# Another order of the stages in an eight-core transform, delta-net and ternary-FFN kernel

**Trace summary.** The page is one execution under the profiler, slowest core; times in us unless marked ns, Lnnn a source line. Parts: engine busy times, 40 slices in busy tenths (PEclk is TensorE's granted clock), DMA queues, the critical chain, the costliest instruction groups (busy, mean ns, idle before and its releaser), DMA issues.

```text
span 578.1 us, 12488 instructions; the slowest of 8 cores (568.2 to 578.1 us)
## 1 busy us (share of the span) xinstructions
PE 471.7 (82%) x4788; PEld 356.6 (62%) x4788; DVE 332.9 (58%) x855; ACT 295.8 (51%) x821; POOL 232.6 (40%) x310
## 2 busy tenths in 40 slices
PE   0446565564379699999899999999999999999996
PEld 0335444443258587887577976688776777566662
DVE  1423632225267525565476988888836676578674
ACT  1035444135237533466356776476745666556773
POOL 2122441225120342007443077662355565366664
PEclk9955555555599899999898999999999999999999
DMA  8999999998699999688520012100000000100100
GB/s 235 326 336 334 331 335 338 333 334 267 202 323 327 322 298 338 219 298 298 182 79 1 2 24 69 39 1 1 2 2 1 37 1 1 38 2 0 38 2 36
DMA packets 19899, 91.78 MB, mean 159 GB/s; under 512 B 3776, under 2 KB 6208, under 8 KB 11520
## 3 DMA queue, kind: packets, MB, share of 16 engines
q1 hardware_dynamic: 14640, 74.73, 38.6%
q0 software_dynamic: 4240, 13.90, 7.5%
q10 hardware_dynamic: 960, 2.36, 1.4%
HBM read 86.78 MB, written 4.19 MB: 157 GB/s over the span
## 4 chain that ended last, share of the span: by engine, by line
PE 53%; DMA 20%; DVE 11%; issue 7%; ACT 5%; POOL 4%; SPq 1%; DVEq 0%; ACTq 0%; POOLq 0%
DMA table<-in_table 20%; PE bank L529 12%; PE bank L724 10%; PE bank L238 9%; PE bank L738 6%; PE bank L553 3%; PE bank L631 2%; PE bank L563 2%; DVE ch_k L1149 2%; PE bank L676 1%; DVE acc_u L1245 1%; PE bank L664 1%; POOL acc_u L1343 1%; DVE ch_v L1149 1%; PE bank L674 1%
## 5 line engine op out<-in xcount | busy, mean ns | idle before, releaser
L238 PE MATMUL bank<-table,x_scaled 128*32 128x128 f32 x2048 | 96.4, 345 | 57.5 <-DMA table<-in_table 39.6
L238 PEld LDWEIGHTS bank<-table,x_scaled 128*32 128x32 f32 x2048 | 74.3, 137 | 74.2 <-issue 72.8
L1354 POOL DMA_DIRECT2D w_raw<-in_w_all x49 | 27.4, 559 | 149.4 <-DVE w_below L1032 100.1
L1343 POOL TENSOR_TENSOR acc_g<-acc_g 128x256 f32<-128x256 f32 x44 | 37.1, 843 | 64.1 <-DVE acc_g L1245 63.9
L724 PE MATMUL bank<-yt_hi,w_ternary 128*128 128x256 f16 x264 | 60.2, 274 | 0.9 <-DVE ch_v L1149 0.8
L724 PE MATMUL bank<-yt_lo,w_ternary 128*128 128x256 f16 x264 | 60.0, 274 | 0.0
L246 ACT ACTIVATE z_stage<-bank 128x512 f32<-128x512 f32 x32 | 19.1, 596 | 76.4 <-PE bank L238 76.4
L1245 DVE SCALAR_TENSOR_TENSOR acc_g<-bank,w_scale,acc_g 128x256 f32<-128x256 f32 x88 | 38.5, 478 | 32.6 <-ACT acc_g L946 32.6
L529 PE MATMUL bank<-xt_hi,wa_hi 128*128 128x256 f16 x192 | 52.4, 273 | 0.0
L529 PE MATMUL bank<-xt_hi,wa_lo 128*128 128x256 f16 x192 | 52.3, 272 | 0.0
L529 PE MATMUL bank<-xt_lo,wa_hi 128*128 128x256 f16 x192 | 52.3, 272 | 0.0
(11 more groups left out here) (210 smaller groups left out, 1156.4 us busy)
## 6 DMA issues: line engine op xcount, KB each, us to landing
table<-in_table SPq DMA_DIRECT2D x64, 1024.0 KB, 9.4
w_raw<-in_w_all POOLq DMA_DIRECT2D x53, 256.0 KB, 7.6
x_in<-in_x SPq DMA_DIRECT2D x1, 2056.0 KB, 11.8
out<-h SPq DMA_DIRECT2D x8, 256.0 KB, 2.1
z<-z_stage SPq DMA_DIRECT2D x112, 16.0 KB
z_tok<-z ACTq DMA_DIRECT2D x3, 512.0 KB, 4.5
dft_sb<-in_dft SPq DMA_DIRECT2D x1, 512.0 KB, 22.4
w_tok<-z ACTq DMA_DIRECT2D x1, 512.0 KB, 7.5
```

Source lines behind the costliest of these rows:

```text
L238: mm = self.nc.tensor.matmul(out, flat[:, j, m * R:m * R + GROUP], table[:, i, j, :], start=(j == 0 and m > 0), stop=(j == J - 1), tile_po ...
L1343: nc.gpsimd.tensor_tensor(first, first, second, ALU.add).then_inc(sems[f"{kind}_sum"], 1)
L1354: pool.dma_start(raw_of(kind, i), w_all[A_PIECES + i if kind == "m" else i]).then_inc(raw_loaded[n % RAW_RING], 16)
```

**Old kernel.**

| | before |
|---|---|
| median of 3 runs (lowest to highest) | 579.35 us (577.96 to 580.77) |
| the profiled execution, its own time | 579.93 us |
| its span on the slowest core (8 cores: 568.2 to 578.1) | 578.1 us |
| busy in the span: TensorE matmul / VectorE / ScalarE / GpSimd | 471.7 / 332.9 / 295.8 / 232.6 us |
| read from HBM | 86.78 MB |
| mean granted TensorE clock of that core | 0.879 |

**Task.**

```python
# tokenizer: spherical-harmonic synthesis; x is (32, 256, 257, 2)
coeff = complex(x[..., 0], x[..., 1]) * sqrt_eig
h = irfft(einsum('nlm,mlk->nkm', coeff, pct), n=512, norm='forward')   # (32, 256, 512)
# gated delta net, one head of 512, T = 256
q, k, v = (silu(causal_dwconv(ln @ w.T, conv)) for ...)   # ln = layernorm(h), 4 taps
beta = sigmoid(ln @ b_w.T); g = -exp(A_log) * softplus(ln @ a_w.T + dt_bias)
q = l2norm(q) * 512 ** -0.5; k = l2norm(k)
# per token: S = S * exp(g); S += k (v - k S) * beta; o = q S
h = h + (rmsnorm(o) * o_norm_w * silu(ln @ g_w.T)) @ o_w.T
# feed-forward, weights rounded to {-1, 0, 1} * mean|w| per group of 128, FFN_DIM = 1408
h = h + (silu(layernorm(h) @ Wg.T) * (layernorm(h) @ Wu.T)) @ Wd.T
```

**Patch.** Only the list `ORDER` changes; the stages and their code are the same, as many of each. Counted from the list: unit 1's return (`z.1`) stands behind table step 43 instead of 37; the number of steps between the two returns is 11 instead of 5. The first Gram matrix (`kk.0`) stands behind step 40 instead of 42, and `dft0.1` behind 43 instead of 46. `setup` comes first. Ahead of unit 0's return there are 32 table steps and 29 weight pieces in both lists; behind step 22 and ahead of that return, 17 pieces instead of 13. The list ends `F F E d d d d` instead of `F d E d d`.

```diff
@@ -57,19 +57,19 @@
 
 
 ORDER = """
-L m L L setup m L m L L L m L L m m m L m L L m m L L L m m m L L L L m L m m L L L L m L L m L a L L m m a m L a a L a L a a a
-z.0 a dft0.0 a dft1.0 nx.0 L m a L xt.0 a L k0.0 ba.0 L k1.0 L a z.1 sk.0 bb.0 q0.0 q1.0 a L decay.0 sq.0 L v0.0 L v1.0 L ss.0 L a
-sv.0 kk.0 L a vt.0 norm.0 gk.0 qk.0 L gate1.0 t0.0 gq.0 L ct1.0 L tct1.0 lb.0 a dft0.1 ct2.0 L a tct2.0 a dft1.1 ct3.0 L nx.1 L
-cr.0 gate0.0 tct3.0 xt.1 ct4.0 L k0.1 tct4.0 ba.1 L k1.1 ct5.0 bb.1 q0.1 tct5.0 L q1.1 sk.1 sq.1 L L v0.1 ct6.0 L decay.1 tct6.0
-cr.1 v1.1 w0.0 w1.0 L a oa.0 o.0 L ss.1 og.0 L qk.1 kk.1 ot.0 norm.1 gq.1 L lb.1 gk.1 m L sv.1 h0.0 L L t0.1 h1.0 ln.0 m L vt.1
-ct1.1 L ny.0 gate0.1 tct1.1 yt.0 ct2.1 z.2 m gate1.1 tct2.1 m dft0.2 dft1.2 ct3.1 tct3.1 F nx.2 ct4.1 tct4.1 xt.2 F ct5.1 ba.2
-k0.2 k1.2 sk.2 tct5.1 bb.2 q0.2 q1.2 ct6.1 decay.2 tct6.1 v0.2 F v1.2 w0.1 w1.1 m o.1 kk.2 sq.2 oa.1 qk.2 sv.2 og.1 ss.2 m d
-norm.2 z.3 gq.2 gk.2 gate0.2 F m lb.2 dft0.3 d ot.1 m vt.2 r.2 h0.1 d t0.2 m h1.1 ct1.2 F tct1.2 ln.1 dft1.3 gate1.2 ct2.2 F
-tct2.2 nx.3 F d ct3.2 xt.3 F tct3.2 d m ba.3 k0.3 bb.3 ct4.2 m k1.3 tct4.2 q0.3 q1.3 d decay.3 v0.3 ct5.2 sk.3 d tct5.2 F sq.3
-ny.1 ct6.2 v1.3 tct6.2 d m F w0.2 w1.2 m ss.3 sv.3 F o.2 oa.2 kk.3 lb.3 qk.3 norm.3 d gate1.3 gk.3 og.2 gq.3 ot.2 yt.1 gate0.3 F
-h0.2 d t0.3 F d F h1.2 ct1.3 F vt.3 tct1.3 d ct2.3 F ln.2 d tct2.3 F d ny.2 ct3.3 d F tct3.3 d F d F ct4.3 d F tct4.3 F yt.2 ct5.3
-d r.3 tct5.3 F d ct6.3 F d tct6.3 d w1.3 w0.3 F o.3 oa.3 og.3 F d d ot.3 F h0.3 F d F h1.3 d ln.3 F ny.3 d F d F d F yt.3 d d F F
-d d F d F d F d F F d d F F d F d d F d E d d
+setup m m L L L a m a m L L L m L L L L L L L m m m L L L L L m L L m L L L m m L m m m L L m m L L m m a L a m L a a L a L a a
+z.0 a dft0.0 dft1.0 L L nx.0 a xt.0 m m k0.0 L a ba.0 a L k1.0 a L L bb.0 q0.0 q1.0 L sq.0 v0.0 L sk.0 decay.0 v1.0 kk.0 ss.0 L a
+L a sv.0 qk.0 norm.0 gk.0 L z.1 vt.0 gate1.0 gq.0 t0.0 dft0.1 L lb.0 ct1.0 L tct1.0 a dft1.1 L nx.1 ct2.0 L tct2.0 gate0.0 ct3.0 L
+tct3.0 xt.1 ct4.0 L tct4.0 k0.1 ct5.0 L ba.1 L k1.1 cr.0 a sk.1 q0.1 L L q1.1 tct5.0 L a sq.1 v0.1 ct6.0 L tct6.0 L bb.1 v1.1 w0.0
+w1.0 oa.0 og.0 ss.1 o.0 L L kk.1 sv.1 L a ot.0 decay.1 lb.1 qk.1 norm.1 gq.1 cr.1 gk.1 L L m h0.0 L t0.1 h1.0 m ct1.1 vt.1 L L
+ln.0 ny.0 gate0.1 tct1.1 yt.0 ct2.1 z.2 m gate1.1 m tct2.1 dft0.2 dft1.2 ct3.1 tct3.1 nx.2 F ct4.1 tct4.1 xt.2 F ct5.1 ba.2 k0.2
+k1.2 sk.2 bb.2 tct5.1 q0.2 q1.2 ct6.1 decay.2 tct6.1 v0.2 F v1.2 w0.1 w1.1 m oa.1 o.1 sq.2 ss.2 m z.3 og.1 d kk.2 sv.2 qk.2 norm.2
+gq.2 gate0.2 lb.2 gk.2 ot.1 m F dft0.3 d m r.2 vt.2 h0.1 d t0.2 m h1.1 ct1.2 ln.1 F tct1.2 dft1.3 gate1.2 ct2.2 F nx.3 tct2.2 F d
+ct3.2 xt.3 F tct3.2 ba.3 k0.3 k1.3 bb.3 ct4.2 m d m tct4.2 q0.3 q1.3 decay.3 v0.3 d ct5.2 sk.3 d tct5.2 F ct6.2 v1.3 sq.3 tct6.2 m
+d F w0.2 ny.1 w1.2 ss.3 m o.2 oa.2 sv.3 kk.3 norm.3 lb.3 qk.3 gk.3 og.2 gq.3 F vt.3 ot.2 d yt.1 gate0.3 F h0.2 d t0.3 d ct1.3 F
+tct1.3 h1.2 F gate1.3 d ct2.3 ln.2 F tct2.3 F d F d ct3.3 F tct3.3 d F ny.2 d ct4.3 d F F tct4.3 d F yt.2 ct5.3 d r.3 F tct5.3 d F
+ct6.3 d tct6.3 d F w1.3 w0.3 F oa.3 d o.3 og.3 d F d ot.3 F h0.3 F d F h1.3 ln.3 d F d ny.3 F d F yt.3 d d F d F F d F d F d F d F
+d d F F d d F F E d d d d
 """
```

**After the run.** The edit cost 0.88% of the run time.

The new order is slower: 584.93 us (median of 20 runs, lowest 581.13) against 579.27 us (median of 20, lowest 577.71); the ratio is 1.0088, 95% interval 1.0072 to 1.0103, or 5.1 us more. The medians themselves differ by 5.7 us; the ratios compare only executions in the faster of the chip's two states, and a difference called "by the ratio" goes by them. The profiled execution took 583.1 us, its span on the slowest core 581.1 us.

What follows compares the result with a forecast made beforehand. The prediction took table transfers as the bound up to about 275 us, then a nearly always busy TensorE. It summed 579.35 - 3.3 - 1.1 + 1 = 575.95 us, predicting 576.0 us, range 568.5 to 583.5 us.

Steps and rivals of the forecast that it cites:

- Both orders have all 32 first steps and 29 weight pieces ahead of the return ..., so it stays.: Wait for unit 0's return, the largest idle stretch, 11.79 us: nothing fills it in either order, so it was taken as unchanged.
- The way to a slower kernel named beside the forecast: Before unit 0's return: 17 weight pieces, not 13, behind step 22 delay it about 8 us; 584 us; slower by over 0.5%: 0.23.
- The gain from the first Gram matrix, 3.3 us: At 195 to 205 us: the Gram matrix, moved ahead of table steps 41 and 42, fills TensorE's idle time, saving 3.3 us.
- from the first key product, 1.1 us: At 168.77 us: the first key product no longer stands behind the table step that runs there, saving 1.1 us.
- The hole of 3.3 us: From 195 to 205 us of the old order: TensorE busy for 6.74 of 10 us, so 3.3 us idle, taken as gain.
- cost no new wait: Behind the Gram matrix: the two steps pushed back add no wait, as TensorE is saturated and transfers have room (share 0.55).
- The later request of unit 1's return, 1 us against: Unit 1's return, 7.5 us to land, is read only a few jobs after its later request: estimated 1 us lost.
- The part behind the last table step: From the last table step to the end: the order was said to change little there; no term in the sum.

**Why the prediction was wrong.**

The prediction was 576.0 us, faster; the measured time is 584.93 us, 5.1 us slower by the ratio.

**Main cause.** The first stages of the new list hold up the table transfers between 20 and 60 us, in a part of the kernel that is bound by them: a core moves 287 and 307 GB/s in the two stretches of 20 us (means of 8 cores), against 326 and 337 GB/s in the old order and 327 and 336 GB/s with these stages spread as in the old list. Nothing makes it up before unit 0's return. The old order with only the part ahead of unit 0's return taken from the new one took 587.26 us, 7.1 us more than before by the ratio (4.0 to 10.3); the new order with its first 24 entries spread as in the old one took 581.08 us, 3.8 us less than the new order by the medians and 3.1 us by the ratios. The mechanism was read off three engines: ScalarE's list begins with setup, so it stands until the constants land at 30 us; then six weight pieces, against two before, stand ahead of table step 4 in a ring of 4 buffers, and so ahead of its copy of the second step pair's result. Its copies of the first two pairs' results come 8 to 10 us late; SyncE stores those copies ahead of its next table requests, so the requests are late too (14.6 us of waiting for copies up to 100 us, against 2.6 us). By 140 us a core had moved 43.79 instead of 45.23 MB. At the 0.335 MB per us of a full stretch that is 4.3 us, of the 5.2 us by which unit 0's return came later on the mean.

**The step that failed: "Both orders have all 32 first steps and 29 weight pieces ahead of the return ..., so it stays."** The prediction took the time up to unit 0's return as the same in both orders, because as many stages stand ahead of it, and put nothing for it into the sum. The wait itself stayed (12.79 against 11.79 us), but it began 8.6 us later on the slowest core. On the mean of the cores the return came 5.2 us later (158.8 against 153.6 us). Equal counts are equal bytes, and they take equal time only where the transfers never pause. The new order paused them.

**The way to a slower kernel named beside the forecast** said that weight pieces, each 7.6 us to land through four buffers, would hold back the table steps, so that the return comes 8 us later and the kernel takes 584 us. The time came true, and so did the kind of mechanism (the latest core's return was 8.1 us later), but not its place, so that the number agreed is in part luck: the delay was put on the 17 instead of 13 pieces behind step 22. With the start spread as in the old list, those 17 pieces were still there, and the return came at 154.9 us, 1.3 us behind the old order. The larger part was the move of setup to the first place together with the pieces packed behind the third step. The prediction said that the new order puts fewer pieces into the early steps; up to step 22 that is so, but ahead of step 4 there are six instead of two, and it never followed these first stages on ScalarE and SyncE.

**The gain from the first Gram matrix, 3.3 us, and from the first key product, 1.1 us.** Both stages did start sooner, but most of that was no gain. With only the part of the list behind the return changed, and counted from the return (means of 8 cores), the first key product started 1.3 us sooner and the Gram matrix 3.4 us (4.7 us in the new order); two table steps of about 1 us each on TensorE, which used to run ahead of the Gram matrix, make up about 2 of these. The sum counted two things wrongly:

- The hole of 3.3 us was that of one core. From 195 to 205 us of the old order TensorE is idle for 1.8 us on the mean of the 8 cores (0 to 3.3). The waits for tables between the return and the last step did fall, from 6.7 to 4.2 us on the mean, but other waits grew: all of TensorE's idle time there fell only from 11.4 to 10.1 us.
- Work put off was taken for time saved. Unit 1's inverse transform started 4.7 us sooner, but it stands behind 43 table steps instead of 46; only 0.7 of the 4.7 us was idle time less, and the other 4.0 us were work of TensorE still to be done behind it. At the last step pair's copy 1.1 us were left (2.8 us in the new order, where the return was late), and 0.9 us were lost behind it.

With only that part of the list changed the kernel took 579.27 us, a ratio of 0.9987 (0.9958 to 1.0016): all of it together was worth 0.75 us by the ratio (2.4 us gained to 0.9 us lost), not 3.4 us. The claim that the steps pushed back "cost no new wait" fits 235 to 245 us, where TensorE stayed busy for 10.00 of 10 us.

**The later request of unit 1's return, 1 us against.** TensorE waited for it 0.4 us on the mean in the new order, and not at all on its slowest core, so there the term was too large. With only the part behind the return changed the mean was 0.9 us, but uneven: 0 on four cores and 3.4 us on one, which was the slowest.

**The part behind the last table step** was left out of the sum. From the last copy of a step pair to the end it takes 290.5 or 290.6 us on the mean in all five kernels that have the new list there, and 289.6, 289.6 and 290.1 us in the three that have the old one. What in it costs the 0.4 to 1.0 us was not tried.

**What to carry to other kernels.**

In a stretch bound by transfers, compare two orders by when each engine in the chain of requests can act, not by how many stages stand ahead: follow the first stages through the engine that issues the transfers and whatever it must store or wait for first. A stage that waits for late data (constants, a ring buffer that is still full) must not stand, in an in-order engine, ahead of the copy that frees the next request. And when a stage is pulled forward past others, count the others as still to be paid before calling the difference a gain.

**What the runs showed of the hardware.**

- A transfer of 512 KB on ScalarE's queue, beside a steady stream of 1 MB tables and 256 KB pieces, took 4.2 to 10.1 us to land where it was asked for early (old order, and the old order with only the part ahead of unit 0's return new), 8.4 to 12.2 us in the new order, and 8.2 to 14.2 us on seven of eight cores (6.2 us on the other) with only the part of the list behind unit 0's return new. The longest ended in a stretch in which its core moved 258 GB/s with its DMA engines busy for 0.90 of the time, not a full rate, so the rate alone does not explain it; the cause stays open.
- In the new order the cores fell apart at the return: four started unit 0's inverse transform at 155.2 to 156.8 us (cores 1, 2, 4 and 6) and four at 159.6 to 163.8 us. Before, all eight lay within 150.9 to 155.7 us. Why the same list costs some cores 0 to 4 us and others 6 to 11 us was not tried; the slowest core of the profiled execution (core 3, 163.8 us) is one of the late four.
- A core can be given more than an even share of the transfers. From 195 to 205 us of the kernel after, core 3 moved 404 GB/s while core 2 moved 236 GB/s. Core 2's busy times in that stretch:

```profile
195.00:205.00 10.00, 8.48 (x122) 7.74 (x120) 7.32 (x15) 9.43 (x14) 5.96 (x6) 1.00 0.73 236
```

The fullest of the 40 slices of either kernel move 333 to 338 GB/s. The Trainium skill's page "HBM Reference", Specifications, says that the two cores of a pair share a domain, about 358 GB/s for each when both stream and about 425 GB/s for one that streams alone. The two rates here, 404 beside 236 GB/s, agree with a shared domain if cores 2 and 3 are such a pair, which no run here shows by itself. Their sum, 640 GB/s, is also what cores 0 and 1, 2 and 3, 4 and 5, 6 and 7 each moved together in the same stretch of the old order (638 to 652 GB/s), where each core had 316 to 333. An uneven share may be how late cores catch up between the return and the last step (127.0 instead of 129.8 us on the mean), and that was not tested either.
